# Masked attention's first pairs inside the experts' tail, another product order in the causal attention, and a reordered scan end

**Trace summary.** How to read it: one execution, slowest core, us unless ns; L and a number is a source line. 1 busy time by engine, 2 the same in 40 slices (tenths; PEclk the granted TensorE clock), 3 DMA queues, 4 the chain that set the end, 5 groups by cost and what they waited for, 6 DMA issues and landing times. The chain is left out here.

```text
span 958.4 us, 25493 instructions
## 1 busy us (share of the span) xinstructions
PE 796.0 (83%) x9286; PEld 438.8 (46%) x9286; DVE 726.3 (76%) x2428; ACT 557.2 (58%) x1407; POOL 208.1 (22%) x228
## 2 busy tenths in 40 slices
PE   5899999998866689679757268799699999999876
PEld 2477777776422234224213056466376334343343
DVE  5688888887369999999999778465566486767866
ACT  3698988989674766757525147555244533333445
POOL 1366766766100000000000023000320000000046
PEclk9999999999997799889779599799699999999999
DMA  7111111110000000000000070300175000000001
GB/s 257 30 47 42 38 39 44 38 27 2 2 0 0 0 1 1 0 1 1 0 1 1 1 184 14 166 4 5 45 267 218 1 1 1 1 1 1 1 13 33
DMA packets 23422, 36.67 MB, mean 38 GB/s; under 512 B 5668, under 2 KB 19748, under 8 KB 21156
## 3 DMA queue, kind: packets, MB, share of 16 engines
q1 hardware_dynamic: 23336, 35.53, 11.8%
HBM read 34.48 MB, written 1.05 MB: 37 GB/s over the span
## 5 line engine op out<-in xcount | busy, mean ns | idle before, releaser
L505 ACT ACTIVATE xa_prob<-xa_s,xa_nmax 128x257 f32<-128x257 f32 x256 | 128.1, 503 | 21.1 <-DVE xa_nmax L642 19.3
L789 POOL TENSOR_TENSOR xa_prob<-xa_prob,xa_rinv 128x1028 f32<-128x1028 f32 x64 | 121.5, 1900 | 76.7 <-DVE xa_rinv L649 75.8
L642 DVE CUSTOM_DVE_ANT_0 xa_s<-xa_s_ps,xa_nbias 128x257 f32<-128x257 f32 x256 | 93.2, 420 | 12.3 <-ACT xa_prob L505 6.4
L1784 POOL TENSOR_TENSOR mo_disp_t<-mo_disp_t,mo_rst 128x256 f32<-128x256 f32 x16 | 9.8, 615 | 346.8 <-DVE mo_rst L1745 346.8
L335 PE MATMUL xa_t_ps<-identity,xa_prob 128*128 128x128 f32 x512 | 69.5, 279 | 4.0 <-ACT xa_p_t L514 1.8
L632 DVE COPY xa_kvs<-xa_kv_ps 128x512 f32<-128x512 f32 x64 | 44.1, 689 | 34.3 <-PE xa_kv_ps L309 34.3
L335 PEld LDWEIGHTS xa_t_ps<-identity,xa_prob 128*128 128x128 f32 x512 | 54.8, 141 | 25.6 <-issue 25.6
L514 ACT COPY xa_p_t<-xa_t_ps 128x1024 f32<-128x1024 f32 x64 | 63.4, 991 | 2.2 <-PE xa_t_ps L335 2.2
L948 PE MATMUL ss_bank<-ss_xs,ss_wx 128*128 128x512 f32 x128 | 58.9, 609 | 4.8 <-DVE ss_eps L1402 3.1
L2496 PE MATMUL ca_v_ps<-ca_w_vo,ca_xn_t 128*32 128x512 f32 x512 | 61.2, 596 | 0.5 <-DVE ca_v L2685 0.5
L962 PE MATMUL ss_bank<-ss_xs,ss_wx 128*128 128x512 f32 x128 | 59.9, 624 | 0.0
(11 more groups left out here) (380 smaller groups left out, 1861.2 us busy)
## 6 DMA issues: line engine op xcount, KB each, us to landing
xa_ctx_t<-in_ctx_t SPq DMA_DIRECT2D x64, 128.5 KB, 2.1
room<-in_ctx_t SPq DMA_DIRECT2D x8, 1028.0 KB, 6.6
room<-in_ctx_n SPq DMA_DIRECT2D x8, 1024.0 KB, 4.9
ss_wx<-in_ss_wx SPq DMA_DIRECT2D x1, 2048.0 KB, 7.9
xres<-in_x SPq DMA_DIRECT2D x4, 256.0 KB, 5.5
out_x<-xres SPq DMA_DIRECT2D x4, 256.0 KB, 2.3
ma_mask_u<-in_mask SPq DMA_DIRECT2D x4, 128.5 KB
room<-in_ca_wk SPq DMA_DIRECT2D x1, 512.0 KB, 3.5
```

Source lines behind the costliest of these rows:

```text
L505: nc.scalar.activation(prob[:, r, g, :], s_sb[:, b, g, :], ACT.Exp, bias=nmax[:, r, g:g + 1], scale=-1.0, accum_out=rsum[:, r, g:g + 1]).t ...
L642: nc.vector.tensor_tensor_reduce(out=s_sb[:, b, g, :], in0=s_ps[:, g, 0:S], in1=nbias[:, g, :], scale=1.0, scalar=3e38, op0=ALU.add, op1=A ...
L789: nc.gpsimd.tensor_tensor(prob[:, r, :, :], prob[:, r, :, :], bc(rinv[:, r, :].rearrange("p (g o) -> p g o", o=1), (P, G, S)), ALU.mult).t ...
```

**Timings so far.**

| what | value |
|---|---|
| median time, 3 runs (range) | 965.69 us (963.86 to 965.86) |
| the profiled execution, its span | 960.14 us, 958.4 us |
| TensorE, VectorE busy | 796.0 us (83%), 726.3 us (76%) |
| ScalarE, GpSimd busy | 557.2 us (58%), 208.1 us (22%) |
| granted clock of the profiled execution | 0.933 |
| granted clock between 680 and 700 us | 0.58 |

**Computes.**

```python
x = x + _L0_xattn_ref(_layernorm(x), ctx_1024, ...)     # cross attention
x = x + _L0_attn_ref(_layernorm(x), ...)                # state-space scan
x = x + _L0_ffn_ref(_layernorm(x), ...)                 # soft mixture of experts
x = x + _L1_xattn_ref(_layernorm(x), ctx_1024, mask, ...)  # masked cross attention
x = x + _L1_attn_ref(_layernorm(x), ...)                # causal attention
x = x + _L1_ffn_ref(_layernorm(x), ...)                 # routed linear

# masked attention
Q, K, V = query @ Wq + bq, key_value @ Wk + bk, key_value @ Wv + bv
scores = jnp.einsum('bqh,bkh->bqk', Q, K) / jnp.sqrt(hid)
scores = jnp.where(key_mask[:, None, :], scores, -1e9)
out = jnp.einsum('bqk,bkh->bqh', jax.nn.softmax(scores, axis=-1), V) @ Wo + bo

# causal attention: 16 heads of 64
a = jnp.einsum('nhtd,nhsd->nhts', q, k) * scale
a = jax.nn.softmax(jnp.where(causal, -jnp.inf, a), axis=3)
y = jnp.einsum('nhts,nhsd->nthd', a, v).reshape(n, t, -1) @ w_o
```

**Change tried.** The queries and query-keys of the masked attention's pairs 0 and 1 are computed in `expert_layers`: scales on ScalarE ahead of the hidden layer of tile 11, normalisation on GpSimd, products on TensorE around the last two tiles. The masks of these pairs and the sum of the residual and the output bias, tile by tile, are also made there, on GpSimd. The scales of the masked attention's other tiles use a logarithm and an exponential in place of a root and a reciprocal. In the causal attention the probabilities are turned in 32x32 blocks by VectorE, the normalised rows are multiplied by them first (`weighted_rows`, four products of 32 rows), the result is copied half by VectorE and half by ScalarE, and the joined weights come last, as 16 accumulating products of a tile, one slot later. In the scan the normalisation of token tiles 4 to 11 is moved behind the last step, and the sum over states of the last chunk stands between the two halves of the next chunk's projection.

The core of the diff:

```diff
+def masks_of_pair(nc, pool, pairs, mask_u8, u, j, past):
+
+    nc.gpsimd.tensor_copy(pairs.keep[:, j, :, :], mask_u8[:, bass.ds(u * 2, 2), :]).then_inc(pairs.keep_ready, 1)
+    pool.wait_ge(pairs.keep_ready, u + 1)
+    pool.sem_inc(past, 1)
+    nc.gpsimd.tensor_scalar(pairs.drop[:, j, :, :], pairs.keep[:, j, :, :], -1e9, 1e9, ALU.mult, ALU.add).then_inc(pairs.drop_ready, 1)
...
                     turn(c + 1)
-                    project_in(c + 1)
+                    project_in(c + 1, range(0, 2))
                 if c >= 1:
                     reduce_y(c - 1)
                 if more:
+                    project_in(c + 1, range(2, 4))
                     step_sizes(c + 1)
...
-                if not after and gap == 0 and 10 <= l < 18:
-                    centred(l - 10)
-                if not after and gap == 1 and 11 <= l < 19:
-                    normed(l - 11)
-                if not after and gap == 0 and 23 <= l < 27:
-                    centred(l - 15)
-                if not after and gap == 1 and 25 <= l < 29:
-                    normed(l - 17)
+                if not after and gap == 0 and 14 <= l < 18:
+                    centred(l - 14)
+                if not after and gap == 1 and 15 <= l < 19:
+                    normed(l - 15)
...
-            token_floors()
+            for t in range(CT, AHEAD):
+                centred(t)
+            for t in range(CT, AHEAD - 1):
+                normed(t)
             scaled_y(CH - 1)
-            token_units()
+            normed(AHEAD - 1)
             for kb in range(2):
                 gated_y(CH - 1, kb)
+            token_floors()
             residual(CH - 1)
+            token_units()
             for i in range(CT):
                 row_stats(CH - 1, i)
...
+            def turn_x(u):
+                pe.wait_ge(pairs.xn_ready, u + 1)
+                for i in range(2):
+                    last = nc.tensor.transpose(turn_ps[u][:, i * P:i * P + P], pairs.xn[:, u, i, :], ident[:, :])
+                last.then_inc(pairs.xnt_mm, 1)
+
+            def queries(u):
+                if u == 0:
+                    pe.wait_ge(masked[1], masked[2])
+                pe.wait_ge(pairs.xnt_ready, u + 1)
+                nc.tensor.matmul(q_ps[u], w_q[:, :], pairs.xn_t[:, u, :, :].rearrange("p i c -> p (i c)"), start=True, stop=True).then_inc(pairs.q_mm, 1)
+
+            def query_keys(u):
+                pe.wait_ge(pairs.q_ready, u + 1)
+                nc.tensor.matmul(qk_ps[u], w_kt[:, :], pairs.q_t[:, u, :, :].rearrange("p i c -> p (i c)"), start=True, stop=True)
+                for i in range(2):
+                    last = nc.tensor.matmul(b_ps[u][:, i:i + 1], pairs.q_t[:, u, i, :], b_k[:, :], start=True, stop=True)
+                last.then_inc(pairs.qk_mm, 1)
...
             for t in range(T):
                 second(t)
+                if t == T - 1:
+                    queries(1)
+                    query_keys(0)
                 if t + 1 < T:
                     hidden(t + 1)
+                if t == T - 2:
+                    turn_x(0)
+                    turn_x(1)
                 combine(t)
                 if t + 2 < T:
                     gather(t + 2)
+                if t == T - 2:
+                    queries(0)
+            query_keys(1)
...
+            def first_scales():
+                act.wait_ge(pairs.eps_set, 1)
+                act.wait_ge(pairs.mv_ready, QT)
+                nc.scalar.activation(pairs.log_var[:, :], mv[:, 0:QT, 1], ACT.Ln, bias=pairs.eps[:, :]).then_inc(pairs.log_ready, 1)
+                act.wait_ge(pairs.log_ready, 1)
+                nc.scalar.activation(rstd[:, 0:QT], pairs.log_var[:, :], ACT.Exp, scale=-0.5).then_inc(pairs.rstd_ready, 1)
...
             for t in range(1, T):
+                if t == FIRST - 1:
+                    nc.scalar.preload_act_table_set("natural_log_exp_and_others")
                 slots_in(t)
+                if t == FIRST - 1:
+                    first_scales()
+                    nc.scalar.preload_act_table(ACT.Gelu)
                 hidden(t)
-            nc.scalar.preload_act_table(ACT.Sqrt)
+            xnt(0)
+            xnt(1)
+            nc.scalar.preload_act_table_set("natural_log_exp_and_others")
+            queries(0)
+            queries(1)
+            query_keys(0)
+            query_keys(1)
...
+        @block.gpsimd
+        def _(pool):
+            def normalise(u):
+                if u == 0:
+                    pool.wait_ge(pairs.rstd_ready, 1)
+                for i in range(2):
+                    t = 2 * u + i
+                    last = nc.gpsimd.tensor_scalar(pairs.xn[:, u, i, :], xres[:, t, :], mv[:, t, 0:1], rstd[:, t:t + 1], ALU.subtract, ALU.mult)
+                last.then_inc(pairs.xn_ready, 1)
+            pool.wait_ge(masked[1], masked[2])
+            for u in range(2):
+                masks_of_pair(nc, pool, pairs, mask_u8, u, u, past_p)
+            for t in range(T):
+                if t == FIRST - 1:
+                    normalise(0)
+                if t == FIRST:
+                    normalise(1)
+                pool.wait_ge(res_ready, t + 1)
+                nc.gpsimd.tensor_tensor(pairs.x_bo[:, t, :], xres[:, t, :], b_o[:, :], ALU.add).then_inc(pairs.xbo_ready, 1)
...
             for u in range(2):
-                turn_x(u)
-                queries(u)
-                query_keys(u)
                 scores(u, u)
...
             norm.scalar(act)
-            nc.scalar.preload_act_table_set("natural_log_exp_and_others")
             act.wait_ge(w_ld, W_LD)
-            xnt(0)
-            queries(0)
-            query_keys(0)
-            xnt(1)
-            queries(1)
             exps(0, 0)
-            query_keys(1)
             xnt(2)
             exps(1, 1)
             steps(act, slot, 4)
...
+            nc.vector.memset(first.eps[:, :], EPS).then_inc(eps_set, 1)
+            scores(0, 0)
             norm.vector(dve)
-            nc.vector.memset(first.eps[:, :], EPS).then_inc(eps_set, 1)
-            normalise(0)
-            normalise(1)
-            scores(0, 0)
             normalise(2)
             scores(1, 1)
-            dve.wait_ge(xbo_ready, 1)
+            dve.wait_ge(xbo_ready, T)
...
+            def weighted_rows(t):
+                pe.wait_ge(pt_ready, t + 1)
+                if t == 0:
+                    pe.wait_ge(rows_ready, 1)
+                if t < QT - 1:
+                    pe.wait_ge(xnt_ready, t + 1)
+                for b in range(NB):
+                    rows = slice(N * b, N * b + N)
+                    nc.tensor.matmul(px_ps[:, b, :], xn[rows, t, :], p_t[rows, :, :], start=True, stop=True).then_inc(px_mm, 1)
...
             def outputs(t, j):
-                pe.wait_ge(pt_ready, t + 1)
-                pe.wait_ge(v_ready, NB * t + NB)
+                pe.wait_ge(low_ready, 2 * t + 2)
+                pe.wait_ge(high_ready, 2 * t + 2)
                 if later(t):
                     pe.wait_ge(res_ready, t)
-                for g in range(G):
-                    for b in range(NB):
-                        last = nc.tensor.matmul(o_ps[N * b:N * b + N, 0:D], p_t[:, g, N * b:N * b + N], v[:, j, b, g, :],
-                                                start=(g == 0), stop=(g == G - 1), skip_group_check=True)
+                for h in range(H):
+                    last = nc.tensor.matmul(o_ps[:, 0:D], px[:, j, h, :, :], w_vo[:, h % HG, h // HG, :], start=(h == 0), stop=(h == H - 1))
                 last.then_inc(out_mm, 1)
...
             def slot(t, j):
                 q, i = t // QT + 1, t % QT
-                for half in range(2):
-                    for b in range(2 * half, 2 * half + 2):
-                        values(t, j, b)
-                    if t == 0 and half == 0:
-                        turn_x(1)
-                    if q < T // QT:
-                        for h in range(HG * i + 2 * half, HG * i + 2 * half + 2):
-                            sources(q, h)
-                if t == T - 2:
-                    turn_route(1)
+                if q < T // QT:
+                    for h in range(HG * i, HG * i + 2):
+                        sources(q, h)
+                if later(t):
+                    outputs(t - 1, 1 - j)
+                if 1 <= t < QT - 1:
+                    turn_x(t + 1)
+                if q < T // QT:
+                    for h in range(HG * i + 2, HG * i + HG):
+                        sources(q, h)
+                if t + 1 < T:
+                    scores(t + 1)
                 if t == T - 1:
                     for group in range(routes.GROUPS):
+                        turn_route(group)
+                    for group in range(routes.GROUPS):
                         route_scores(group)
-                turn_p(t, j)
-                if t + 1 < T:
-                    scores(t + 1)
-                outputs(t, j)
-                if t < 2:
-                    turn_x(t + 2)
-                if t == T - 3:
```

(121 more changed lines are left out.)

135 lines of the change are left out of this document (67 added, 68 removed).

**Outcome.** Run time went down by 1.5%.

The kernel with the change took 951.83 us (median of 4 runs, 948.88 to 953.45), the kernel before beside it 965.78 us (963.86 to 966.51): a ratio of 0.9851, 95% interval 0.9828 to 0.9873, or 14.0 us faster (12.3 to 16.6).

A forecast was written before the change was run, and what follows sets the result against it. Nothing overlaps at the masked attention's start, and TensorE limits the causal stage. Net 9 us there, minus 1 causal, plus 2 scan and 1 split projection, gives 11 us faster, 954.5 us; range 945 to 964, faster given 0.82.

The forecast's parts named there:

- The start: Passage from experts to masked attention: first probabilities turned about 6 us behind the experts instead of 18, 12 us less.
- The experts' cost: Expert layers: two table loads and a scale in tile 11, plus extra products in the last two tiles, add 3 us.
- The causal stage: Causal attention, TensorE the limit: per-tile products 4.4 to 5.9 us against 5.5, roughly even; with the tail, 1 us slower.
- The outputs' passes: Causal attention: 32 passes per tile with new 128x128 weights, 0.107 to 0.152 us each, 3.4 to 4.9 us.
- the four products of 32 rows: Causal attention: four products of 32 rows and 512 columns per tile, row groups overlapping, estimated at 1.0 us.
- The tail behind the last softmax: End of causal attention: exposed tail grows by some 3 us, partly won back in the first slot.
- The scan: Scan: sixteen VectorE operations leave the recurrence and go under an idle 3.34 us, 2 us faster.
- the split projection: Scan: splitting the next chunk's projection into halves may give 1 us.
- The other side: Causal outputs load weights first, 0.19 us a pass, and softmax waits: about 24 us, near 979 us; slower given 0.13.

**Why the prediction was right.**

The forecast was 954.5 us, 11 us faster (which from 965.69 would be 954.7); it took 951.83, 14.0 us faster, inside the range of 945 to 964. The main cause is the one that it named, the start of the masked attention: with this part of the change alone the kernel took 953.89 us against 965.61 before, 11.7 of the 14.0 us. Of the smaller terms several were off, and that they nearly cancel is luck.

**The start, 12 us forecast.** The step was that two chains of normalise, turn, query and key products stood one behind the other on the path. The traces show 18.15 us from the experts' last moments to the first pair's turned probabilities before and 5.38 after, 12.8 us less. With one of the two chains moved the stretch took 10.21 us, so each chain was on the path. The GpSimd addition that stretched VectorE's normalisation of the second pair to 4.71 us was not: with masks and bias alone moved, that normalisation took 0.60 us and the kernel 965.14 us, no change. Before, TensorE ran this start at half clock (granted 0.50 between 676 and 694 us), and the chains of products paid for that too: a pair's query product took 1.22 us there and takes 0.70 inside the experts.

**The experts' cost, 3 us forecast.** It was 1.8 us between the two profiles: 4.83 us in tile 11 where it took 3.91, since two table loads of 1.28 us stand in ScalarE's order there, and 0.4 to 0.5 in each of the last two tiles. Much of the loads is hidden by the pipeline of tiles: loads and scale operations hold ScalarE for 3.1 us.

**The causal stage, 1 us slower forecast.** The sum held and its parts did not: between the two profiles the stage is 0.3 us longer. The outputs' passes were put at 0.107 to 0.152 us and run at 3.73/32 = 0.117; the four products of 32 rows were put at 1.0 us and take 1.07 to 1.14. So most slots are 0.43 us shorter (9.70 to 9.27), where the forecast called it even, and with a first slot 2.4 us shorter the tiles take 7.8 us less. Ahead of the first slot 1.0 us is lost, because VectorE normalises eight tiles there (2.14 us) in place of four (1.12). The tail behind the last softmax was put at 3 us and grew by 7.0: the last weighted rows wait 2.5 us behind the turns and scores of the next stage's routing, which hold TensorE to 895.4 us while the turned probabilities are ready at 892.9, and the last outputs, 1.08 us before, take 5.47 (3.84 in the kernel with the causal part alone, where the granted clock was 1.00 in place of 0.70). That is the term that was mis-sized. Alone, this part made the kernel 2.5 us slower (968.14 us); with the rest of the change, leaving it out gave 950.06 us against 951.83, which the intervals do not tell apart. The value products stood ahead of the softmax and could run under it; weighted rows and outputs, 1.14 and 5.47 us at the end, stand behind it.

**The scan, 2 us forecast and 1 us for the split projection.** The last chunk's steps became 2.63 us shorter (47.54 to 44.91). The moved operations nearly fit into the idle 3.34 us behind them: the scaling that follows starts 0.4 us later than before, counted from the last step. The split projection gave nothing: the time from the third chunk to the last is 65.9 to 68.4 us in five profiles with the old order and 66.0 to 68.4 in three with the split. Where VectorE had waited 1.48 us for the sum over states and 1.13 for the product that spreads it over the channels (four passes of 512 columns), it waits 2.84 for that spread product with the split, because the second half of the projection now stands ahead of it. With the scan's part alone the kernel was 3.4 us faster, 961.10 against 964.48; 2.2 to 2.6 of that are seen in its trace, and the rest is not placed. In the profiled execution of the whole change 2.2 us were lost again behind the last step: the 0.4 us, and 1.8 because the spread product ran at half clock, 3.78 us in place of 1.98.

**The other side.** The rival was that each output pass must load its 128x128 weights first and takes 0.19 us. The weight loads do last 0.195 us each, but they overlap the passes: 32 take 3.73 us.

The alone-measured parts, -11.7, +2.5 and -3.4, add up to -12.6 against -14.0; the difference is inside their intervals.

**What to carry to other kernels.**

At the start of a pipelined stage, look at the fill: the products of the first two steps stand one behind the other there, here on a TensorE at half clock, and whatever of them needs only early tiles can be done in the stage before, where the engines have gaps. When a product is moved from ahead of a softmax to behind it, count three places apart: the steady slot, the first slot and the tail; a gain per slot is given back by the one tail in which nothing overlaps. An engine that a neighbour holds up for 4 us costs nothing while another chain ends later, so take the collision away alone before crediting it.

**What the runs showed of the hardware.**

Four products of 32 rows and 512 columns, with different row groups and banks, held TensorE for 1.07 us, where one product of 128 rows and 512 columns takes two passes of about 0.43 (four passes, with the end of the last, took 1.98). Four in series would be 4 x 0.86 = 3.4 us by that spacing, an estimate that takes a product of 32 rows to be as long as one of 128, and 3.4/1.07 is 3.2. The Trainium skill, "TensorE: Matmul & The Clock Gate", section "Measured speedup vs the span model", gives 3.07 times for four row tiles of 32 rows and 512 columns; the 3.2 here is near it.

TensorE's clock made the same instructions differ by microseconds between executions: the spread product behind the scan took 1.98 us at a granted clock of 1.00 or 3.78 at 0.50, and the causal stage's first sources took 3.78 or 6.09. The wait ahead of them does not tell which: behind 21.32 us without work ahead of the scan's sum (before) and behind 18.68 (the whole change without the causal part) the spread product took 1.98 us, behind 21.36 (the masked part alone) and 18.67 (the whole change) it took 3.78. What decides it stays open. In the masked part's profile the way from the scan's last step to the expert scores took 20.65 us, in the others 16.8 to 19.0, and the way from the scan's third chunk to its last took 65.9 to 66.0 us in three profiles (granted clock 1.00 over 11 us behind its start) and 68.1 to 68.4 in five (0.85 to 0.87). Some 2 to 4 us of a run are decided there, as much as a part of this change was worth.
